# Turning h and the attention output by DMA in place of TensorE, in a two-block graph network kernel

## The chip, the cores and the metric

The kernel runs on one core of a Trainium2 chip. The metric is the device time of one execution in microseconds. Each core has a matrix engine (TensorE, PE in the rows), three engines for element-wise work (VectorE or DVE, ScalarE or ACT, GpSimd or POOL), and SyncE (SP), which here issues the DMAs. Every engine works through its own instructions in their order; they wait for one another by semaphores. On-chip memory is SBUF, and PSUM with its eight banks, into which TensorE writes.

## The reference

The input x has 128 graphs of 128 nodes with 384 features, adj one 128x128 matrix of zeros and ones for each graph. Two blocks follow each other, each on a normalised input and with a residual:

```
h = relu(layernorm(x))
two layers of:                                    # digcn
    a    = softmax(h h^T / sqrt(384));  delta = a * adj;  attn = delta / sum(delta)
    ctx  = (attn*upper) (h Wl + bl) + diag(attn) (h Ws + bs) + (attn*lower) (h Wr + br)
    h    = relu(layernorm(ctx) * ln_w + ln_b)
x = x + h
h = relu(layernorm(x))
q, k, v = h Wq, h Wk, h Wv + bv                   # 12 heads of 32
a = softmax(q k^T * scale + adj);  o = a v
x = x + o Wo + bo
```

## The kernel before

**Tiling.** One graph is one tile: 128 nodes on the partitions, 384 features along them, as three chunks of 128 (C = 3). Every float32 operand of a product is split into two f16 halves, high and low, and a product is three matmuls (`three`, L1068): high by high, high by low, low by high. A product over features needs h with features on the partitions, so h is turned: three 128x128 blocks for each half.

**The three turns of h and the one of o.** s = 0 is the input of layer 0, s = 1 that of layer 1, s = 2 that of the attention block. VectorE makes h_nat (`normalise` L671, or `shift` L769 for s = 1), TensorE turns its three blocks into a PSUM bank (`transposes`, L1074, a transpose being recorded as a matmul with the identity), ScalarE takes the high half out of PSUM with a ReLU (`hT_hi_of`, L494), VectorE the low half (`hT_lo_of`, L683). The attention output o_nat goes the same way (`transpose_o`, `oT_hi_of`, `oT_lo_of`) ahead of `project_out`. The probabilities are turned differently: ScalarE and GpSimd write both halves into prob_hl (`probs_hi`, `probs_lo`), and SP issues one DMA transpose per group of heads (`turn_probs`, L329), four per graph, into pT.

**The rest of a layer.** `graph_scores` makes h h^T; ScalarE's `graph_exp` its exponentials; `attn_sides` and `soft_diagonal` weigh them by adj; `node_values` makes the three products with Wl, Ws, Wr, `side_values` and `self_copy` take them out of PSUM; `weigh_values` applies the attention; `digcn_ctx`, `total`, `total_squared`, ScalarE's `squares_of`, `digcn_var`, GpSimd's `rstd_of`, `digcn_scale` and `shift` are the layer's normalisation, in this order of dependence.

**The rest of the attention.** `project_qk`, `qk_hi`, `qk_lo`, `head_scores` on TensorE and then on VectorE, `shift_top`, `head_exps`, `probs_hi`, `probs_lo`, `turn_probs`, `weigh_by_probs`, `inverse_sums`, `inverse_kept`, `head_outputs`, the turn of o, `project_out`, `output`, `store`.

**Order.** A software pipeline runs over the graphs (`run_pipeline`, L290): step t works on the newest graph t and, in later stages, on the graphs before it; `t.back(n)`, written g1 to g5, is the graph n steps older. Each engine has its order of one step written out by hand (`step`, on SP, GpSimd, ScalarE, VectorE and TensorE), and follows it strictly. Most tiles exist once, so a writer of the next graph also waits for the last reader of the graph before. In TensorE's step the lines with `pe.wait_ge` hold back a product until its PSUM bank has been read. Before the change `weigh_values(0, t)` and `shift(0, t)` stand near the end of a step, and `transposes(1, ...)` and `graph_scores(1, ...)` of the same graph at the beginning of the next one.

Of the kernel before, what the change touches and what calls it, by code (L numbers as in the profile page):

```python
# [91 lines left out]
def two_gnn_blocks(nc, x, adj, w_digcn, b_digcn, ln_w, ln_b, w_mha, bv, bo, out):  # L92
# [11 lines left out]
    with ExitStack() as ctx:  # L104
# [49 lines left out]
        hT_hi = [sb(f"hT_hi{s}", [128, C, 128], F16) for s in range(3)]  # L154
        hT_lo = [sb(f"hT_lo{s}", [128, C, 128], F16) for s in range(3)]
# [42 lines left out]
        oT_hi = sb("oT_hi", [128, C, 128], F16)  # L198
        oT_lo = sb("oT_lo", [128, C, 128], F16)
# [4 lines left out]
        u_ps = [banks[7][:, 0:128], banks[0][:, 0:128]]  # L204
        adjT_ps, expT_ps = banks[3][:, 0:128], banks[4][:, 0:128]
        val_ps = [(banks[0], banks[4], banks[7]), (banks[5], banks[3], banks[6])]
        ctx_ps = [banks[0], banks[4]]
        t_ps = {0: banks[0][:, 0:D], 1: banks[0][:, 0:D], 2: banks[2][:, 0:D]}
        q_ps, k_ps, v_ps = banks[0], banks[3], banks[2]
        s_ps = [banks[7], banks[5], banks[1], banks[6]]  # L210
        pv_ps = banks[1][:, 0:H * (HD + 1)]
        oT_ps = banks[7][:, 0:D]
        wo_ps = banks[4][:, 0:D]
# [15 lines left out]
        tr_done = [sem(f"tr_done{s}") for s in range(3)]  # L229
# [6 lines left out]
        pv_done, oT_done, wo_done = sem("pv_done"), sem("oT_done"), sem("wo_done")  # L236
# [20 lines left out]
        squares_made = [sem(f"squares_made{l}") for l in range(L)]  # L257
        hT_hi_made = [sem(f"hT_hi_made{s}") for s in range(3)]
# [31 lines left out]
        def run_pipeline(eng, step):  # L290


            first, last = 3, B // 2
# [6 lines left out]
            for pair in range(last, last + 2):  # L300
                for parity in range(2):
                    step(Graph(pair, parity, B - 1))
# [3 lines left out]
        def _(sp):  # L306
# [21 lines left out]

            def turn_probs(r, g):  # L329
# [5 lines left out]
                else:  # L335
# [3 lines left out]
                                       prob_hl[:, r].rearrange("p a c m -> p (a c m)")).then_inc(probs_turned[r], 16)  # L339

# [16 lines left out]
            def step(t):  # L357
                g1, g2, g3, g4 = t.back(1), t.back(2), t.back(3), t.back(4)
                if t.exists():
                    if not t.first():  # L360
                        load_x(t)
                    if not t.first():
                        load_adj(t)
                if g3.exists():
                    turn_probs(3, g3)
                    turn_probs(1, g3)
                    turn_probs(0, g3)
                    turn_probs(2, g3)
                if g4.exists():
                    store(g4)  # L370
# [7 lines left out]
        def _(pool):  # L378
# [28 lines left out]
            def scale_adj(g):  # L407

                pool.wait_ge(adj_loaded[g.parity], g.loads())
                if g.back(1).begun():  # L410
                    pool.wait_ge(score_made[0], g.back(1).done())
# [31 lines left out]
            def step(t):  # L443
                g1, g2, g3, g4 = t.back(1), t.back(2), t.back(3), t.back(4)
                if g3.exists():
                    residual_and_bias(g3)
                if g2.exists():
                    scale_adj(g2)
                if g4.exists():
                    v_lo_of(g4)  # L450
                if t.exists():
                    rstd_of(0, t, ln0_step[2])
                    diagonal_adj(t)
                if g1.exists():
                    self_bias(1, g1)
                if g3.exists():
                    probs_lo(3, g3)
                if g2.exists():
                    rstd_of(3, g2, res_step[3])
                if g3.exists():  # L460
                    probs_lo(2, g3)
                if g1.exists():
                    rstd_of(2, g1, ctx_var_made[1])
                if g3.exists():
                    probs_lo(1, g3)
                if t.exists():
                    self_bias(0, t)
                if g3.exists():
                    probs_lo(0, g3)
                if t.exists():  # L470
                    rstd_of(1, t, ctx_var_made[0])
# [13 lines left out]
        def _(act):  # L485
# [8 lines left out]
            def hT_hi_of(s, g, last_read):  # L494

                act.wait_ge(tr_done[s], g.done())
                if g.back(1).begun():
                    act.wait_ge(last_read, g.back(1).done())
                act.activation(hT_hi[s][:, :, :], t_ps[s].rearrange("p (c n) -> p c n", c=C), ACT.Relu).then_inc(hT_hi_made[s], 1)  # L499
# [64 lines left out]
            def oT_hi_of(g):  # L564
                act.wait_ge(oT_done, g.done())
                if g.back(1).begun():
                    act.wait_ge(wo_done, g.back(1).done())
                act.activation(oT_hi[:, :, :], oT_ps.rearrange("p (c n) -> p c n", c=C), ACT.Copy).then_inc(oT_hi_made, 1)
# [7 lines left out]
            def step(t):  # L576
                g1, g2, g3, g4 = t.back(1), t.back(2), t.back(3), t.back(4)
                if g4.exists():
                    score_sums(3, g4)
                if g1.exists():  # L580
                    hT_hi_of(1, g1, val_done[1][SELF])
                if g3.exists():
                    score_sums(1, g3)
                    head_exps(1, g3)
                if g1.exists():
                    graph_exp(1, g1)
                if g3.exists():
                    probs_hi(1, g3)
                if g1.exists():
                    self_copy(1, g1)  # L590
                if g3.exists():
                    head_exps(3, g3)
                if t.exists():
                    hT_hi_of(0, t, val_done[0][SELF])
# [745 lines left out]
```

## Time and profile before

| | |
|---|---|
| median of 3 runs | 3041.59 us (3039.66 to 3046.52) |
| the profiled execution | 3024.52 us, its span 3022.8 us |
| mean granted TensorE clock | 0.992 |
| TensorE, VectorE, ScalarE, GpSimd busy | 93%, 91%, 65%, 46% of the span |
| DMA queue of SP | 24.2% of the time of 16 DMA engines |
| DMA transposes | 512 of pT, 2.7 us to landing in the median |

The first 75 us of the span prepare the weights; then the pipeline runs to the end. Busy shares are of one profiled execution. A line number is that of the kernel before. In a timeline the first number is the start in us from the beginning of the span, the second the duration; where a row stands for several instructions in a row, xN gives how many. Matmuls overlap, so the distance from one start to the next is what a product takes of TensorE, not the duration.

### The profile page before, as it was taken

What the parts mean: (1) busy time and instruction counts of PE and PEld (TensorE: products, weight loads), DVE (VectorE), ACT (ScalarE), POOL (GpSimd) and SP (SyncE); (2) the same over time, 40 slices, a digit from 0 to 9 for tenths busy, and PEclk for the clock granted to TensorE, in tenths of its full rate; (3) what the DMA queues carried; (4) which work ended last, traced back from release to release, by engine and by line L of the source; (5) the groups of instructions that cost most, each with busy time, mean ns of one, the idle gap of its engine ahead of it and who ended that gap; (6) DMA issues with size and microseconds to landing.
All of it is one profiled execution on the core that took longest, in us unless ns stands there. A gap on an engine that the chain in (4) does not pass through costs nothing. (4 is left out here: it accounts for less than half of the span.)

```text
span 3022.8 us, 95931 instructions
## 1 busy us (share of the span) xinstructions
PE 2824.5 (93%) x30464; PEld 1967.8 (65%) x30464; DVE 2753.5 (91%) x10706; ACT 1965.4 (65%) x7307; POOL 1394.7 (46%) x1809
## 2 busy tenths in 40 slices
PE   0899999999999999999999999999999999999996
PEld 0566666666666666666666666666666666666664
DVE  7699999999999999999999999999999999999995
ACT  1366666666666666666666666666666666666665
POOL 0244444444444444444444444444454444444443
PEclk9999999999999999999999999999999999999997
DMA  3122222222222222222222222222222222222222
GB/s 117 19 55 53 57 56 52 57 56 52 60 53 52 60 53 54 58 53 55 59 53 53 60 52 53 60 50 55 60 53 54 58 53 54 58 53 55 57 53 53
DMA packets 471375, 168.12 MB, mean 56 GB/s; under 512 B 416816, under 2 KB 471344, under 8 KB 471344
## 3 DMA queue, kind: packets, MB, share of 16 engines
q1 hardware_dynamic: 470624, 167.73, 24.2%
q8 instruction: 15, 0.25, 0.0%
q14 instruction: 16, 0.13, 0.0%
q10 hardware_dynamic: 720, 0.01, 0.0%
HBM read 41.83 MB, written 25.17 MB: 22 GB/s over the span
## 5 line engine op out<-in xcount | busy, mean ns | idle before, releaser
L1070 PE MATMUL bank<-wd_hi,hT_hi 128*128 128x384 f16 x2304 | 753.4, 327 | 0.0
L1071 PE MATMUL bank<-wd_lo,hT_hi 128*128 128x384 f16 x2304 | 753.2, 327 | 0.0
L1072 PE MATMUL bank<-wd_hi,hT_lo 128*128 128x384 f16 x2304 | 753.0, 327 | 0.0
L538 ACT ACTIVATE score_junk<-score_neg 128x128 f32<-128x128 f32 x1536 | 452.7, 297 | 248.0 <-DVE top_neg L839 247.5
L528 ACT ACTIVATE prob<-score_neg,shifted_top 128x128 f32<-128x128 f32 x1536 | 499.5, 389 | 94.7 <-DVE shifted_top L780 94.7
L433 POOL TENSOR_TENSOR prob_hl<-prob,prob_hl 128x384 f16<-128x384 f32 x512 | 497.9, 973 | 118.4 <-ACT prob_hl L562 118.4
L398 POOL TENSOR_TENSOR rstd<-var,half_neg 128x1 f32<-128x1 f32 x512 | 312.8, 611 | 348.3 <-DVE var L796 267.3
L839 DVE CUSTOM_DVE_ANT_0 score_neg<-bank,adj_s,scl 128x128 f32<-128x128 f32 x1536 | 438.5, 346 | 1.2 <-issue 1.1
L1070 PE MATMUL bank<-hT_hi,wm_hi 128*128 128x128 f16 x2304 | 395.7, 220 | 2.5 <-DVE hT_lo L686 2.5
L1071 PE MATMUL bank<-hT_lo,wm_hi 128*128 128x128 f16 x2304 | 395.7, 220 | 0.0
L1072 PE MATMUL bank<-hT_hi,wm_lo 128*128 128x128 f16 x2304 | 395.6, 220 | 0.0
L1110 PE MATMUL bank<-val,sides 128*128 128x386 f32 x1024 | 384.1, 497 | 0.0
L499 ACT ACTIVATE hT_hi<-bank 128x384 f16<-128x384 f32 x384 | 188.5, 491 | 274.4 <-PE bank L1078 271.6
L1078 PE MATMUL bank<-ident,h_nat 128*128 128x128 f32 x1152 | 205.1, 287 | 169.3 <-DVE h_nat L676 151.8
L1072 PEld LDWEIGHTS bank<-wd_hi,hT_lo 128*128 128x128 f16 x2304 | 226.0, 98 | 150.2 <-issue 1.9
L1071 PEld LDWEIGHTS bank<-wd_lo,hT_hi 128*128 128x128 f16 x2304 | 226.1, 98 | 126.7 <-issue 1.5
L1070 PEld LDWEIGHTS bank<-wd_hi,hT_hi 128*128 128x128 f16 x2304 | 226.1, 98 | 125.4 <-issue 1.7
L404 POOL TENSOR_TENSOR self_val<-self_raw,bd 128x384 f32<-128x384 f32 x256 | 255.7, 999 | 110.4 <-ACT self_raw L546 110.4
L426 POOL TENSOR_TENSOR x_bo<-x,bo_b 128x384 f32<-128x384 f32 x128 | 128.3, 1003 | 358.7 <-DVE out_sb L789 358.7
L538 ACT ACTIVATION_READ_ACCUMULATOR score_junk<-score_neg 128x1 f32 x1536 | 288.6, 188 | 0.0
L1078 PEld LDWEIGHTS bank<-ident,h_nat 128*128 128x128 f32 x1152 | 119.8, 141 | 234.0 <-issue 177.2
L756 DVE SCALAR_TENSOR_TENSOR val<-bank,bd 128x384 f32<-128x384 f32 x512 | 258.2, 545 | 10.8 <-PE bank L1072 10.8
(155 smaller groups left out, 7650.7 us busy)
## 6 DMA issues: line engine op xcount, KB each, us to landing
x_in<-in_x SPq DMA_DIRECT2D x128, 192.0 KB, 2.4
out<-out_sb SPq DMA_DIRECT2D x128, 192.0 KB, 1.9
adj_in<-in_adj SPq DMA_DIRECT2D x128, 64.0 KB, 1.8
pT<-prob_hl SPq DMA_TRANSPOSE x512, 2.7
wd_raw<-in_w_digcn SPq DMA_DIRECT2D x6, 576.0 KB, 7.9
wm_raw<-in_w_mha SPq DMA_DIRECT2D x4, 576.0 KB, 11.0
bd<-in_b_digcn SPq DMA_DIRECT2D x6, 192.0 KB, 8.5
lnw<-in_ln_w SPq DMA_DIRECT2D x2, 192.0 KB, 8.1
```

The costliest lines, as they stand in the source:

```text
L398: pool.tensor_tensor(rstd[s][:, :], var2[s][:, :], half_neg[:, :], ALU.pow).then_inc(rstd_made[s], 1)
L404: pool.tensor_tensor(self_val[l][:, :], self_raw[l][:, :], bd[:, l, SELF, :], ALU.add).then_inc(self_made[l], 1)
L433: pool.tensor_tensor(prob_hl[:, r, 1], prob[:, r], prob_hl[:, r, 0], ALU.subtract).then_inc(prob_lo_made[r], 1)
L528: ins = act.activation(prob[:, r, c, :], score_neg[:, r, c, :], ACT.Exp, bias=shifted_top[:, r, c:c + 1], scale=-1.0)
L538: ins = act.activation(score_junk[:, r, c, :], score_neg[:, r, c, :], ACT.Copy, accum_out=score_sum[:, r, c:c + 1])
L756: dve.scalar_tensor_tensor(val[l][:, side, 0:D], val_ps[l][w][:, 0:D], VAL_SCALE, bd[:, l, w, :], ALU.mult, ALU.add).then_inc(val_made[l][ ...
L839: ins = dve.tensor_tensor_reduce(score_neg[:, r, c, :], s_ps[r][:, c * 128:(c + 1) * 128], adj_s[:, :], s_scale_neg, HIGHEST, ALU.add, ALU ...
L1070: pe.matmul(out_ap, a_hi, b_hi, start=first, stop=False)
L1071: pe.matmul(out_ap, a_hi, b_lo, start=False, stop=False)
L1072: return pe.matmul(out_ap, a_lo, b_hi, start=False, stop=last)
L1078: ins = pe.transpose(t_ps[s][:, c * 128:(c + 1) * 128], h_nat[s][:, c * 128:(c + 1) * 128], ident[:, :])
L1110: ins = pe.matmul(ctx_ps[l][:, 0:D + 2], sides[l][:, side, :], val[l][:, side, :], start=side == 0, stop=side == 1)
```

## The change

h and o are split into halves where they stand, in SBUF with nodes on the partitions (h_split, o_split), and SP turns both halves with one DMA transpose each: `turn_h` for s = 0, 1, 2 and `turn_o`, each of [128, 2 x 384] f16 like the turns of the probabilities. The transposes on TensorE go, with the PSUM banks they used, and the banks are assigned anew. TensorE waits for h_turned and o_turned where it waited for the low halves. Every tile still exists once. The order of the step is new on all five engines, and the pipeline is one stage longer: `project_out`, `output` and `store` now belong to g5. The diff, without the removed orders and most of TensorE's waits for banks:

```diff
-        hT_hi = [sb(f"hT_hi{s}", [128, C, 128], F16) for s in range(3)]
-        hT_lo = [sb(f"hT_lo{s}", [128, C, 128], F16) for s in range(3)]
+        h_split = [sb(f"h_split{s}", [128, 2, D], F16) for s in range(3)]
+        hT = [sb(f"hT{s}", [128, 2, C, 128], F16) for s in range(3)]
+        hT_hi, hT_lo = [hT[s][:, 0] for s in range(3)], [hT[s][:, 1] for s in range(3)]
+        o_split = sb("o_split", [128, 2, D], F16)
+        oT = sb("oT", [128, 2, C, 128], F16)
...
+        u_ps = [banks[4][:, 0:128], banks[0][:, 0:128]]
+        adjT_ps, expT_ps = banks[5][:, 0:128], banks[2][:, 0:128]
+        val_ps = [(banks[1], banks[7], banks[3]), (banks[6], banks[7], banks[3])]
+        ctx_ps = [banks[7], banks[2]]
+        q_ps, k_ps, v_ps = banks[6], banks[2], banks[1]
+        s_ps = [banks[6], banks[4], banks[0], banks[5]]
+        pv_ps = banks[5][:, 0:H * (HD + 1)]
+        wo_ps = banks[5][:, 0:D]
...
+            def turn_h(s, read_last, g):
...
+                sp.wait_ge(hT_lo_made[s], ready)
+                sp.dma_start_transpose(hT[s][:, :, :, :].rearrange("p a c n -> p (a c) n"),
+                                       h_split[s][:, :, :].rearrange("p a d -> p (a d)")).then_inc(h_turned[s], 16)
...
-            def hT_hi_of(s, g, last_read):
...
+            def h_hi_of(s, made, g):
...
+                act.activation(h_split[s][:, 0, :], h_nat[s][:, :], ACT.Relu).then_inc(hT_hi_made[s], 1)
...
-            def hT_lo_of(s, g):
+            def h_lo_of(s, g):
...
+                dve.scalar_tensor_tensor(h_split[s][:, 1, :], h_nat[s][:, :], 0.0, h_split[s][:, 0, :],
+                                         ALU.max, ALU.subtract).then_inc(hT_lo_made[s], 1)
...
-            def transposes(s, made, g):
...
-            def transpose_o(g):
```

The new orders of a step, read off the added lines (a name stands for its call; on TensorE the waits that the prediction speaks of stand in brackets):

```
SP      store g5, load_x t, turn_probs(0) g4, turn_h(1) g1, turn_probs(2) g4, turn_probs(1) g4,
        load_adj t, turn_h(0) t, turn_o g4, turn_probs(3) g3, turn_h(2) g2
GpSimd  rstd_of(2) g2, probs_lo(0) g4, self_bias(0) g1, residual_and_bias g3, rstd_of(1) g1, probs_lo(2) g4,
        rstd_of(0) t, probs_lo(1) g4, v_lo_of g4, rstd_of(3) g2, scale_adj g2, probs_lo(3) g3, self_bias(1) g1,
        diagonal_adj t
ScalarE graph_exp(0) g1, head_exps(0) g4, squares_of(1) g2, head_exps(1) g4, probs_hi(0) g4, probs_hi(1) g4,
        self_copy(0) g1, head_exps(2) g4, score_sums(3) g4, squares_of(0) g1, score_sums(2) g4, v_hi_of g4,
        qk_hi(0) g3, qk_hi(1) g3, h_hi_of(1) g1, probs_hi(2) g4, head_exps(3) g3, probs_hi(3) g3, h_hi_of(0) t,
        graph_exp(1) g1, score_sums(0) g3, h_hi_of(2) g2, self_copy(1) g1, o_hi_of g4, score_sums(1) g3
VectorE total_squared(1) g2, soft_diagonal(0) g1, digcn_var(1) g2, rest_of_total(0) g1, digcn_scale(1) g2,
        attn_sides(0) g1, side_values(0, 0) g1, side_values(0, 1) g1, output g5, shift(1) g2, digcn_ctx(0) g1,
        total(0) g1, total_squared(0) g1, residual g2, digcn_var(0) g1, residual_sums g2, digcn_scale(0) g1,
        shift(0) g1, mean_var_of(3) g2, qk_lo(1) g3, h_lo_of(1) g1, qk_lo(0) g3, input_sums t, mean_var_of(0) t,
        pad_kept g4, outer_var(0) t, head_scores(3, 2, 0) g3, outer_var(3) g2, shift_top(3) g3, soft_max g1,
        head_scores(1) g3, shift_top(0) g3, normalise(0) t, side_values(1, 1) g1, soft_max_scaled g1,
        shift_top(1) g3, h_lo_of(0) t, normalise(3) g2, soft_diagonal(1) g1, side_values(1, 0) g1,
        attn_sides(1) g1, inverse_sums g4, h_lo_of(2) g2, inverse_kept g4, head_outputs g4, v_biased g3,
        top_not_zero g3, o_lo_of g4, digcn_ctx(1) g1, shift_top(2) g3, rest_of_total(1) g1, total(1) g1, adj_sides t
TensorE project_out g5 [o_turned], weigh_values(0) g1, project_qk(0) g3 [h_turned 2], project_qk(1) g3,
        head_scores g3 [qk_lo_made 0 and 1], project_v g3, graph_scores(1) g1 [h_turned 1],
        node_values(1, RIGHT) g1, node_values(1, LEFT) g1, weigh_by_probs g4 [probs_turned], transpose_exp g1,
        node_values(1, SELF) g1, weigh_values(1) g1, transpose_adj t, graph_scores(0) t [h_turned 0],
        node_values(0, LEFT) t, node_values(0, SELF) t, node_values(0, RIGHT) t
```

## Rows read from the trace of the kernel before

**Rows 1.** The page, busy time of each engine, its share and its instructions:

```profile
PE 2824.5 (93%) x30464; PEld 1967.8 (65%) x30464; DVE 2753.5 (91%) x10706; ACT 1965.4 (65%) x7307; POOL 1394.7 (46%) x1809
```

**Rows 2.** Timeline of VectorE, 1500 to 1530: start, duration, line, operation, out<-in [idle before]:

```profile
1501.98 0.28 DVE L741 TENSOR_SCALAR weighted_sum<-bank,weighted_sum,scl 128x1 f32<-128x1 f32 x1 [0.67 <-PE bank L1110]
1502.19 0.61 DVE L766 SCALAR_TENSOR_TENSOR ctx_sb<-self_val,row,bank 128x384 f32<-128x384 f32 x1
...
1503.62 0.21 DVE L796 TENSOR_SCALAR var<-squares,weighted_sum 128x1 f32<-128x1 f32 x1
...
1504.74 0.62 DVE L802 SCALAR_TENSOR_TENSOR ln_t<-ctx_sb,rstd,lnw 128x384 f32<-128x384 f32 x1
...
1506.25 0.55 DVE L776 TENSOR_TENSOR h_nat<-ln_t,lnb 128x384 f32<-128x384 f32 x1
...
1524.36 0.28 DVE L741 TENSOR_SCALAR weighted_sum<-bank,weighted_sum,scl 128x1 f32<-128x1 f32 x1 [0.67 <-PE bank L1110]
```

**Rows 3.** Who waited for whom, whole span: total us, times, longest:

```profile
PE bank L1078 <- DVE h_nat L676: 151.8, 129, 67.8
...
DVE weighted_sum L741 <- PE bank L1110: 87.9, 128, 1.7
...
DVE q_lo L820 <- ACT q_hi L554: 53.8, 126, 1.6
```

**Rows 4.** Timeline of TensorE, 1500 to 1515.3, the first matmul of each product:

```profile
1500.33 1.54 PE L1110 MATMUL bank<-val,sides 128*128 128x386 f32 x4
1501.71 0.49 PE L1155 MATMUL bank<-ident,o_nat 128*128 128x128 f32 x3
1502.03 0.22 PE L1070 MATMUL bank<-hT_hi,wm_hi 128*128 128x128 f16 x1
...
1505.05 0.33 PE L1070 MATMUL bank<-wm_hi,oT_hi 128*128 128x384 f16 x1
...
1506.61 0.24 PE L1136 MATMUL bank<-k_hi,q_hi 32*128 32x128 f16 x4
...
1507.44 0.52 PE L1078 MATMUL bank<-ident,h_nat 128*128 128x128 f32 x3
1507.80 0.33 PE L1070 MATMUL bank<-wm_hi,hT_hi 128*128 128x384 f16 x1
...
1509.27 0.22 PE L1070 MATMUL bank<-hT_hi 128*128 128x128 f16 x1
...
1509.77 0.33 PE L1070 MATMUL bank<-wd_hi,hT_hi 128*128 128x384 f16 x1
...
1514.16 0.27 PE L1103 MATMUL bank<-ident,e_u 128*128 128x128 f32 x1
...
1514.27 0.18 PE L1070 MATMUL bank<-v_hi,pT 128*128 128x33 f16 x1
...
1515.18 0.31 PE L1078 MATMUL bank<-ident,h_nat 128*128 128x128 f32 x1
```

**Rows 5.** Groups by line and form, whole span: busy us, mean ns | idle before:

```profile
L562 ACT ACTIVATE prob_hl<-prob 128x384 f16<-128x384 f32 x512 | 262.0, 512 | 0.3
...
L686 DVE SCALAR_TENSOR_TENSOR hT_lo<-bank,hT_hi 128x384 f16<-128x384 f32 x384 | 212.4, 553 | 15.6 <-ACT hT_hi L499 6.1
...
L676 DVE TENSOR_SCALAR h_nat<-x,mean_var,rstd 128x384 f32<-128x384 f32 x128 | 60.8, 475 | 0.9 <-POOL rstd L398 0.9
```

**Rows 6.** The chain that ended last, near its end: start, us, what:

```profile
3008.58 1.21 SPq L338
3009.90 2.75 DMA pT<-prob_hl
```

**Rows 7.** DMA issues of the page: count, KB each, median us to landing:

```profile
out<-out_sb SPq DMA_DIRECT2D x128, 192.0 KB, 1.9
```

**Rows 8.** Windows in the drain: length, busy of PE, PEld, DVE, ACT, POOL, clock, DMA:

```profile
2965.00:2970.00 5.00, 1.74 (x9) 0.70 (x7) 3.82 (x14) 4.56 (x18) 3.73 (x5) 1.00 0.20 39
2970.00:2974.00 4.00, 3.00 (x31) 3.03 (x32) 1.95 (x5) 0.92 (x3) 0.95 (x1) 0.57 0.84 86
```

More of the change, by code:

```diff
@@ L257, in two_gnn_blocks @@
         squares_made = [sem(f"squares_made{l}") for l in range(L)]
+        h_turned = [sem(f"h_turned{s}") for s in range(3)]
         hT_hi_made = [sem(f"hT_hi_made{s}") for s in range(3)]
@@ L290, in run_pipeline @@
         def run_pipeline(eng, step):
-            first, last = 3, B // 2
+            first, last = 4, B // 2
             for pair in range(first):
@@ L299, in run_pipeline @@
                     step(Graph(pair, parity, B - 1))
-            for pair in range(last, last + 2):
+            for pair in range(last, last + 3):
                 for parity in range(2):
@@ L885, in step @@
             def step(t):
-                g1, g2, g3, g4 = t.back(1), t.back(2), t.back(3), t.back(4)
+                g1, g2, g3, g4, g5 = t.back(1), t.back(2), t.back(3), t.back(4), t.back(5)
+                if g2.exists():
+                    total_squared(1, g2)
+                if g1.exists():
+                    soft_diagonal(0, g1)
+                if g2.exists():
+                    digcn_var(1, g2)
+                if g1.exists():
+                    rest_of_total(0, g1)
+                if g2.exists():
+                    digcn_scale(1, g2)
@@ new lines, in step @@
+                if g1.exists():
+                    attn_sides(0, g1)
+                    side_values(0, 0, g1)
+                    side_values(0, 1, g1)
+                if g5.exists():
+                    output(g5)
+                if g2.exists():
+                    shift(1, g2)
+                if g1.exists():
+                    digcn_ctx(0, g1)
+                    total(0, g1)
+                    total_squared(0, g1)
+                if g2.exists():
+                    residual(g2)
@@ new lines, in step @@
+                if g1.exists():
+                    digcn_var(0, g1)
+                if g2.exists():
+                    residual_sums(g2)
+                if g1.exists():
+                    digcn_scale(0, g1)
+                    shift(0, g1)
+                if g2.exists():
+                    mean_var_of(3, res_step[1], res_step[2], g2)
+                if g3.exists():
+                    qk_lo(1, g3)
+                if g1.exists():
+                    h_lo_of(1, g1)
+                if g3.exists():
+                    qk_lo(0, g3)
@@ L902, in step @@
[L902 to L915 removed]
+                    shift_top(0, g3)
@@ L1072, in three @@
                 return pe.matmul(out_ap, a_lo, b_hi, start=False, stop=last)
-            def transposes(s, made, g):
-                pe.wait_ge(made, g.done())
-                for c in range(C):
-                    ins = pe.transpose(t_ps[s][:, c * 128:(c + 1) * 128], h_nat[s][:, c * 128:(c + 1) * 128], ident[:, :])
-                ins.then_inc(tr_done[s], 1)
             def graph_scores(l, g):
@@ L1150, in weigh_by_probs @@
                 ins.then_inc(pv_done, 1)
-            def transpose_o(g):
-                pe.wait_ge(o_step[2], g.done())
-                for c in range(C):
-                    ins = pe.transpose(oT_ps[:, c * 128:(c + 1) * 128], o_nat[:, c * 128:(c + 1) * 128], ident[:, :])
-                ins.then_inc(oT_done, 1)
             def project_v(g):
```

498 lines of the change are left out of this document (221 added, 277 removed).

## The prediction

> **What bounds the kernel now.** I read the page's busy row first: TensorE is busy 93% of the span and VectorE 91% [rows 1]. Two engines that close to full say that the rest of the question is one of order: the period of the loop, and who waits in it. The period comes from the timeline of VectorE: `total` of layer 0 (L741) starts at 1501.98 and again at 1524.36, so one graph takes 22.38 us [rows 2]. The view of waits then says what is slack in those 22.38 us [rows 3]. VectorE waits in two places in every graph: 87.9 / 128 = 0.69 us for `weigh_values(0)` and 53.8 / 126 = 0.43 us for q_hi. Its own work is therefore 22.38 - 1.12 = 21.26 us. TensorE waits for h_nat only, (151.8 - 67.8) / 128 = 0.66 us (the 67.8 is the start-up). So both engines set the period together, and no change can win more than about 1.1 us of 22.38 while VectorE's work stays what it is.
>
> **What is removed.** TensorE loses twelve 128x128 transposes per graph. From start to start three of them take 0.36 us (1507.44 to 1507.80) and those of the attention output 0.32 (1501.71 to 1502.03) [rows 4], so 3 x 0.36 + 0.32 = 1.40 us of TensorE. VectorE and ScalarE lose nothing: the low half of h, now made from SBUF, has two tensor inputs like `shift`, which took 0.55 us [rows 2], and the old hT_lo out of PSUM took 553 ns; ScalarE's copy to f16 from SBUF took 512 [rows 5]. I take 0.55 and 0.51. The bounds for the new `h_lo_of` are 0.47, what the single-input `normalise` takes [rows 5], and 0.62, the two inputs and a scalar of `digcn_scale` [rows 2]; four such instructions (three of h, one of o) are worth -0.3 to +0.3 us of VectorE per graph, and VectorE turns out not to be the bound.
>
> **What is added.** Four more DMA transposes per graph, on SP's queue, of the same shape as the four for the probabilities. Their cost is shown at the end of the run, where nothing hides it: SP spends 1.21 us to issue one, and 2.75 us more pass until it has landed [rows 6]. With the steps between, 4.07 us go by from the start of the issue until TensorE may read. SP's issue time, 8 x 1.21 us and three plain transfers, is far under a period, so the queue's capacity is no bound; its order can be.
>
> **The order, walked.** In the new step one dependence decides. TensorE does `weigh_values(0, g1)` near the start of the step, and later in the same step, for the same graph, `graph_scores(1, g1)`. Between them lies the whole tail of layer 0 and now a turn. I count from the start of `weigh_values(0, g1)`.
>
> VectorE may start `digcn_ctx(0)` at 1.65 (1500.33 to 1501.98, a wait that TensorE ended [rows 2 to 4]). From ctx to `digcn_var` took 1.43 us [rows 2]; the new order puts `total`, `total_squared` and `residual` there, by the lengths in the same timeline some 1.55, so 3.20. From var to `digcn_scale` took 1.12 (GpSimd's rstd lies between), and now only `residual_sums` stands there, so that latency is not shortened: 4.32. Scale takes 0.62 and `shift` waits for it: 5.0. Shift 0.55, then ScalarE's `h_hi_of(1)` 0.51, then `h_lo_of(1)` 0.55, with some 0.05 for each hand-over: 6.75. Then SP 0.08 and the turn 4.07: **10.9 us**.
>
> What TensorE has to do in that time [rows 4]: `weigh_values(0)` 1.38, both `project_qk` 3.02 (1502.03 to 1505.05), `head_scores` some 0.6 (its interval to the next is 0.83 with a wait in it), `project_v` 1.47: 6.5 us. It is not even continuous. `head_scores` waits for `qk_lo(0)`, which VectorE now does after `h_lo_of(1)`, so it starts at about 7.3, with TensorE idle since 4.4 (2.9 us); `project_v` ends at 9.4, and TensorE is idle again until 10.9 (1.5 us).
>
> From `graph_scores(1)` to the next `weigh_values(0)` TensorE's order holds: two times `graph_scores` 0.50 each, three `node_values` of layer 1 and three of layer 0 at 4.39 / 3 = 1.463 each (1509.77 to 1514.16), `weigh_by_probs` 0.91, two single transposes 0.11 each, `weigh_values(1)` 1.38, and `project_out` 1.47, nine matmuls like `project_v`: 13.8 us. Sum 10.9 + 13.8 = 24.7.
>
> Two other turns come close behind. `h_lo_of(0, t)` ends on VectorE some 3.5 us after `graph_scores(1)` starts (`soft_max` waits for those scores, then `head_scores(1)` 0.85, `normalise`, `side_values`), and its turn lands 4.1 us later, when TensorE has done 7.4 us of work: 0 to 0.4 us late. `turn_o(g4)` is issued behind it and lands about when `project_out` wants it (0 to 0.4 late); `turn_probs(3)` and `turn_h(2)` are queued behind `turn_o` in SP, and would land some 0.5 us before `project_qk` needs them in the next step. I take 0.2 for the two: a period of **24.9 us**, 2.52 more than before.
>
> VectorE, with 21.3 us of work, idles some 3.6 us in it. Of its waits the two seen before go, and new ones come: at `digcn_scale(0)` for rstd, and at `soft_max` for the late scores. That TensorE is relieved by 1.40 us buys nothing, because it stands still for 4.4.
>
> Sum: 128 x 2.52 = 323 us. The last graph passes its turns one after another with nothing beside them; one turn with its split took 3.02 us from shift to scores before (1506.25 to 1509.27) and takes 5.9 now, so three or four of them add some 10 us. Together +333. The profiled execution took 3024.52 us with a span of 3022.8, the median of the runs is 3041.59, so 17 us lie between; the difference is put on the median: 3041.6 + 333 = **3375 us**. The likeliest case has its own range from a period of 24.3 to 25.6, which is 3295 to 3465.
>
> **Rivals.**
> *A turn costs no more than a plain transfer.* The rows speak against it: the same shape took 1.21 + 2.75 us, while a store of out_sb, also 192 KB, lands in 1.9 [rows 6, 7]. With no issue time at all that would be 1.9, with as much as a turn's 3.1; at 2.3, nearer to the first, the h of layer 1 would be there at 6.75 + 0.08 + 2.3 = 9.1, and TensorE would come to it only at 9.4, after its wait for `qk_lo(0)`. Period 9.4 + 13.8 = 23.2, still slower: 0.8 x 128 + 10, 3155 us. The Trainium skill (Advanced Engine Details and Errata, X-Bar Transpose (TRN2)) states that transpose DMAs on trn2 are as fast as regular ones; by that rule this rival would be the forecast, and the trace disagrees with it in latency, by 3.96 us against about 2.3. Chance 0.11.
>
> *The clock falls.* TensorE would have two gaps per step, 2.9 and 1.5 us, with 2.1 us of work between them. In the drain of the profile a stretch of 5 us with 1.74 us of work at full clock was followed by 4 us at a granted 0.57, close to the lower level of 1.2 GHz [rows 8]. Against it: the work before that drop was mostly transposes, and the work between my gaps is matmuls. If it came in every step for about as long, 3 to 4 us at 1.2 GHz in place of 2.4 cost half their length, 1.5 to 2 us: a period of 26.4 to 26.9, 3570 to 3635 us. The Trainium skill (TensorE: Matmul & The Clock Gate, the rules under Why this matters for your kernels) warns of idle gaps of TensorE between bursts for this reason; the drop just named agrees. Chance 0.13, and dips in some of the steps would lengthen the likeliest case by less.
>
> *The other side: VectorE alone sets the period.* With 1.40 us taken off TensorE, its 20.2 us fit under VectorE's 21.3, and if the new order hides every turn, both waits of VectorE go: -1.12 x 128 + 10 = -133, 2908 us. The place that decides is again `weigh_values(0)` to `graph_scores(1)`: it must take no more than 21.3 - 13.8 = 7.5 us, where the chain through VectorE and ScalarE alone, with no turn at all, takes 6.75. So a turn would have to be usable 0.7 us after its source is ready; no row shows one under 3.96. Even at 8.6 us there it would be no change. Chance 0.07 for faster, 0.03 for no change.
>
> **How the numbers follow.** Likeliest 0.66, clock 0.13, plain-transfer latency 0.11, the other side 0.07, no change 0.03. Leaving out about 1 in 10 below (the other side and no change) and most of the clock's case above, the range is 3110 to 3530 us. A time within 0.2% of before (6 us) can't be told from no change; faster 0.07, same 0.03, slower 0.90.
>
> **What would show it.** In the loop of the new profile TensorE should be busy some 82% (20.3 of 24.9 us) and VectorE some 85%, with L741 of layer 0 about 24.9 us apart. The waits of TensorE should show some 2.9 us per graph before `head_scores`, put down to VectorE's q_lo, and some 1.5 us before `graph_scores(1)`, put down to the DMA transpose of h. VectorE should wait about 0.8 us at `soft_max`, and a DMA transpose should still take 1.21 us to issue and 2.7 to land. The forecast is wrong if the scores of layer 1 start under 9.5 us after `weigh_values(0)`, if TensorE's wait there goes to something other than the turn or q_lo, or if the granted clock in the loop is well below full.

## The result, and the profile after

The changed kernel takes 3202.43 us (median of 4 runs, 3199.58 to 3204.55) against 3040.62 for the kernel before, measured beside it: 1.053 times as long, 95% interval 1.051 to 1.055, +162 us. The forecast was slower by 333 us. The side came out; the size is half of what was forecast, and of the two waits of TensorE that the forecast named only one came.

The page after, its busy row and three of its DMA issues (count, KB each, median us to landing), to be set beside [rows 1, 7]:

```profile
PE 2707.2 (85%) x28928; PEld 1866.9 (58%) x28928; DVE 2766.0 (86%) x10706; ACT 1924.4 (60%) x7307; POOL 1467.0 (46%) x1809
...
x_in<-in_x SPq DMA_DIRECT2D x128, 192.0 KB, 2.5
out<-out_sb SPq DMA_DIRECT2D x128, 192.0 KB, 1.9
...
hT<-h_split SPq DMA_TRANSPOSE x384, 2.8
```

TensorE lost the 12 transposes per graph (30464 to 28928 instructions) and 117 us of work, and has more time in which it stands still. Both engines fell from over 90% to 85 and 86%: a loss of order, not of work.

The one line that runs once per graph, VectorE's write of out_sb, between 500 and 2700 us of the span, tells the mean period. After:

```profile
L817 DVE SCALAR_TENSOR_TENSOR out_sb<-bank,scl,x_bo x92: 616/618/619, 509.9 to 2684.5; 128x384 f32<-128x384 f32 x92
```

The same line of the kernel before:

```profile
L789 DVE SCALAR_TENSOR_TENSOR out_sb<-bank,scl,x_bo x97: 616/618/619, 513.5 to 2684.1; 128x384 f32<-128x384 f32 x97
```

(2684.5 - 509.9) / 91 = 23.90 us after, (2684.1 - 513.5) / 96 = 22.61 before. The periods of the experiments are worked out in the same way, each from its own profile. So a graph costs 1.29 us more, 128 x 1.29 = 165 us of the 175.0 by which the spans differ (3197.8 and 3022.8); about 10 us are fill and drain.

Waits of the kernel after, whole span, TensorE's and then VectorE's (total us, times, longest), against [rows 3]:

```profile
PE bank L1156 <- DVE q_lo L848: 339.7, 128, 2.9
PE bank L1097 <- DMA hT<-h_split: 87.5, 7, 67.7
PE bank L1097 <- DVE top_neg L867: 24.1, 60, 0.4
...
DVE out_sb L817 <- PE bank L1099: 125.0, 128, 6.0
DVE ln_t L830 <- POOL rstd L432: 94.3, 256, 0.7
```

TensorE waits 339.7 / 128 = 2.65 us per graph at `head_scores` (L1156) for q_lo. It waits for a turn of h only 7 times in the whole run, six times in the first 282 us and once at 3124: between these two no turn is late. The last line but one is a wait that the forecast didn't have: VectorE waits 125.0 / 128 = 0.98 us per graph for `project_out`, ahead of its write of out_sb.

Two steps of TensorE's timeline after, from `weigh_values(0)` (L1130, "b" from here on) over `head_scores` (L1156) to `graph_scores(1)` (L1097, "g"), against [rows 4]:

```profile
1513.12 1.46 PE L1130 MATMUL bank<-val,sides 128*128 128x386 f32 x4
1520.18 0.29 PE L1156 MATMUL bank<-k_hi,q_hi 32*128 32x128 f16 x4 [2.58 <-DVE q_lo L848]
1523.60 0.22 PE L1097 MATMUL bank<-hT 128*128 128x128 f16 x1
...
1537.31 1.46 PE L1130 MATMUL bank<-val,sides 128*128 128x386 f32 x4
1544.53 0.24 PE L1156 MATMUL bank<-k_hi,q_hi 32*128 32x128 f16 x4 [2.75 <-DVE q_lo L848]
1547.18 0.23 PE L1097 MATMUL bank<-hT 128*128 128x128 f16 x1 [0.40 <-DVE top_neg L867]
```

Windows of the same two steps (length, TensorE's busy time, granted clock as a share of 2.4 GHz, DMA share, GB/s), cut at `head_scores`, `project_v` and g:

```profile
1520.10:1521.20 1.10, 1.02 (x36) 0.50 0.43 87
1521.20:1523.60 2.40, 2.40 (x16) 0.61 0.64 124
1523.60:1537.30 13.70, 13.70 (x125) 1.00 0.38 77
...
1544.50:1545.15 0.65, 0.62 (x37) 1.00 0.04 8
1545.15:1547.18 2.03, 1.64 (x16) 1.00 0.84 166
1547.18:1560.90 13.72, 13.71 (x123) 1.00 0.40 80
```

The steps are of two kinds. In the first, the clock falls to its lower level (0.50, 1.2 GHz) by the end of the wait for q_lo; `head_scores` and `project_v` take 3.4 us, and g is at b + 10.48. In the second the clock holds, `project_v` ends early, and g waits 0.40 us for VectorE to read the scores of group 2 (it writes top_neg there), whose bank it needs: b + 9.87. The waits above count 60 steps of the second kind. From g to the next b TensorE works without a pause, 13.71 and 13.72 us at full clock. (9.87 + 10.48) / 2 + 13.71 = 23.89: this is the period.

### The profile page after: what moved, and what is told of

It is laid out like the page before. It is cut to its first block, busy times and chain, and to the rows that moved or that the text cites. A ratio compares the mean times of both kernels' runs of the same rounds, so it can differ in the third digit from the quotient of the medians.

```text
span 3197.8 us, 94382 instructions
## 1 busy us (share of the span) xinstructions
PE 2707.2 (85%) x28928; PEld 1866.9 (58%) x28928; DVE 2766.0 (86%) x10706; ACT 1924.4 (60%) x7307; POOL 1467.0 (46%) x1809
## 4 chain that ended last, share of the span: by engine, by line
PE 64%; DVE 15%; issue 9%; POOL 7%; ACT 2%; DMA 1%; DVEq 1%; SPq 0%; POOLq 0%; ACTq 0%
PE bank L1097 18%; PE bank L1098 18%; PE bank L1099 18%; PE bank L1130 5%; POOL x_bo L460 5%; PE bank L1156 4%; DVE ln_t L830 3%; DVE out_sb L817 2%; DVE h_nat L804 2%; POOL rstd L432 2%; ACT h_split L532 2%; DVE score_neg L867 2%; DVE q_lo L848 2%; DVE h_split L720 1%; DMA hT<-h_split 1%
## 5 line engine op out<-in xcount | busy, mean ns | idle before, releaser
L1097 PE MATMUL bank<-wd_hi,hT 128*128 128x384 f16 x2304 | 753.5, 327 | 0.0
L1098 PE MATMUL bank<-wd_lo,hT 128*128 128x384 f16 x2304 | 753.3, 327 | 0.0
L1099 PE MATMUL bank<-wd_hi,hT 128*128 128x384 f16 x2304 | 752.9, 327 | 0.0
L1098 PE MATMUL bank<-hT,wm_hi 128*128 128x128 f16 x2304 | 394.6, 220 | 0.0
L1097 PE MATMUL bank<-hT,wm_hi 128*128 128x128 f16 x2304 | 394.6, 220 | 0.0
L1099 PE MATMUL bank<-hT,wm_lo 128*128 128x128 f16 x2304 | 394.6, 220 | 0.0
L1156 PE MATMUL bank<-k_hi,q_hi 32*128 32x128 f16 x1536 | 95.0, 255 | 339.7 <-DVE q_lo L848 339.7
L1130 PE MATMUL bank<-val,sides 128*128 128x386 f32 x1024 | 375.2, 488 | 0.6 <-DVE val L784 0.6
L552 ACT ACTIVATE square_junk<-ctx_sb 128x384 f32<-128x384 f32 x256 | 132.3, 517 | 305.2 <-DVE ctx_sb L794 305.2
L1099 PEld LDWEIGHTS bank<-wd_hi,hT 128*128 128x128 f16 x2304 | 226.1, 98 | 150.2 <-issue 2.0
L1097 PEld LDWEIGHTS bank<-wd_hi,hT 128*128 128x128 f16 x2304 | 230.6, 100 | 125.4 <-issue 1.7
L1098 PEld LDWEIGHTS bank<-wd_lo,hT 128*128 128x128 f16 x2304 | 226.1, 98 | 126.5 <-issue 1.5
L1156 PEld LDWEIGHTS bank<-k_hi,q_hi 32*128 32x128 f16 x1536 | 54.5, 110 | 358.3 <-DVE q_lo L848 184.5
L532 ACT ACTIVATE h_split<-h_nat 128x384 f16<-128x384 f32 x384 | 199.8, 520 | 98.3 <-DVE h_nat L708 61.1
## 6 DMA issues: line engine op xcount, KB each, us to landing
wm_raw<-in_w_mha SPq DMA_DIRECT2D x4, 576.0 KB, 10.9
```

What stands on the lines that cost most here:

```text
L1097: pe.matmul(out_ap, a_hi, b_hi, start=first, stop=False)
L1098: pe.matmul(out_ap, a_hi, b_lo, start=False, stop=False)
L1099: return pe.matmul(out_ap, a_lo, b_hi, start=False, stop=last)
L1130: ins = pe.matmul(ctx_ps[l][:, 0:D + 2], sides[l][:, side, :], val[l][:, side, :], start=side == 0, stop=side == 1)
L1156: ins = pe.matmul(s_ps[r][:, c * 128:(c + 1) * 128], q[rows, c, :], k[rows, c, :], start=start, stop=stop)
```

## Experiments

Three theories. **A**: the path from b over VectorE's tail of layer 0, q_lo, `head_scores`, `project_v` to g sets the period, with a turn of 2.8 us that is not late. **B**: the forecast's turn of 4.07 us. **C**: what costs is TensorE's clock alone. Ratios are to the kernel before, timed beside each; its median was 3018 to 3041 us, so ratios are compared, not times. The rows of waits are those of the stretch 1000 to 2000, and so are the means of a place in the step.

**k1_two_turns.** A second turn of the same h, into a tile that nobody reads, ahead of `turn_h(1)`:

```diff
                 sp.wait_ge(hT_lo_made[s], ready)
+                if s == 1:
+                    sp.dma_start_transpose(spare[:, :, :, :].rearrange("p a c n -> p (a c) n"),
+                                           h_split[s][:, :, :].rearrange("p a d -> p (a d)")).then_inc(spare_turned, 16)
```

> The changed kernel with one more turn of the same h (into a spare tile) issued just ahead of the turn of h for layer 1, so that this lands 1.21 to 1.3 us later. Theory A (order): a turn is there 2.8 us after its issue starts, 9.2 us after weigh_values(0) starts, while TensorE comes to the scores of layer 1 only at 9.9 (held by head_scores(2) on VectorE) or 10.5 (steps with a slow clock); so the delay costs 0 to 0.6 us per step, some 0.35 on average: 3202 + 45 = 3247 us. Theory B (late turn, as in the prediction): the turn is what the scores wait for, and the whole delay is paid: 3202 + 1.25 x 128 = 3360 us.

Measured 1.0865 (1.0847 to 1.0883), +0.67 us per step by the out_sb line. TensorE's waits:

```profile
PE bank L1161 <- DVE q_lo L853: 106.8, 40, 2.8
PE bank L1102 <- DMA hT<-h_split: 26.7, 24, 1.4
```

A turn that comes 1.26 us later (SP's next issue) is late in 24 of 40 steps, by 1.1 us in the mean. It isn't the full 1.26 of B, and more than A's 0.35: the turn had a slack, but only about 0.6 us (1.26 - 0.67) and not the 0.9 that A took.

**k2_v_first.** `project_v` ahead of `head_scores`, so that TensorE has its 1.47 us of work while it waits for q_lo:

```diff
+                    project_v(g3)
...
                     head_scores((0, 1, 2, 3), g3)
...
-                    project_v(g3)
```

> The changed kernel with project_v ahead of head_scores on TensorE, so that its 1.47 us lie in the time in which TensorE waits for q_lo. Theory A (order): the scores of layer 1 then wait for head_scores(2) of VectorE in every step, 9.9 us after weigh_values(0) in place of 9.9 and 10.5 in turn: a period of 23.6, 3202 - 38 = 3164 us. Theory B (late turn): nothing changes, 3202. Theory C (the clock is what costs): the two gaps stay, the clock keeps falling, 3202 or more.

Measured 1.1256 (1.1238 to 1.1275), period 25.58, granted clock 0.898: A and B are far off, and only C's open "3202 or more" allows it, without having said how. TensorE's waits:

```profile
PE bank L1097 <- DVE top_neg L867: 77.0, 39, 2.0
PE bank L1156 <- DVE q_lo L848: 47.2, 39, 1.3
```

TensorE's windows in the same run, g at 1511.05:

```profile
1505.00:1508.40 3.40, 2.27 (x25) 1.00 0.52 116
1508.40:1511.00 2.60, 0.68 (x36) 0.97 0.67 131
1511.00:1514.00 3.00, 2.95 (x16) 0.50 0.43 83
```

The waits are about as long in sum as in the changed kernel (124 against 120 us in 1000), but split in two, 1.2 and 2.0 us per step. The second now stands right before g, and the clock is low in the 3 us after it, in which g and `node_values` stand: work that nothing hides. In the changed kernel the low clock fell on `head_scores` and `project_v`, which had some slack behind them: the 0.40 us that g otherwise waits.

**k3_warm.** The changed kernel's order, with `project_v` once more, as filling, ahead of `head_scores` (its first result is overwritten by the second):

```diff
+                    project_v(g3, False)
...
                     head_scores((0, 1, 2, 3), g3)
...
                     project_v(g3)
```

> The changed kernel with project_v run twice, once ahead of head_scores as filling (its result is made again by the second), so that the clock has no reason to fall. It prices the slow clock alone: if the clock costs 0.6 us in every second step, as the trace reads, the clock is back at 0.99, project_v takes 1.47 in each step, and the time is 3202 - 38 = 3164 us, as with project_v first. If the clock costs nothing, 3202. If it costs more than the trace shows (theory C), under 3150.

Measured 1.0414 (1.0396 to 1.0433), clock 0.991. TensorE does 1.47 us more work per graph and the kernel gets faster: the period goes from 23.90 to 23.52, so the clock's falls cost 0.38 us per step, 49 us over the 128 graphs (by the ratios, 1.053 to 1.041, some 35 us). C is right in that, and only in that: with the clock full, some three quarters of the loss remain.

**k4_v_first_2_first.** k2, and VectorE reads the scores of group 2 first, whose bank g needs:

```diff
-                    head_scores(3, g3)
                     head_scores(2, g3)
+                    head_scores(3, g3)
                     head_scores(0, g3)
```

> project_v ahead of head_scores, and VectorE does head_scores(2) first of its four. Theory A (order): then the turn of h, at 9.2 to 9.3 us after weigh_values(0), is the last wait ahead of the scores of layer 1, period 9.3 + 13.7 = 23.0: 3202 - 0.85 x 128 = 3093 us, still slower than before. Theory B (late turn, 10.9): no gain, 3202.

Measured 1.0578 (1.0553 to 1.0604). TensorE's waits:

```profile
PE bank L1097 <- DMA hT<-h_split: 66.0, 42, 1.6
```

Here the turn is what g waits for, as forecast, because all else was moved out of its way. One step of it, b and g of TensorE:

```profile
1493.45 1.46 PE L1130 MATMUL bank<-val,sides 128*128 128x386 f32 x4
...
1502.92 0.22 PE L1097 MATMUL bank<-hT 128*128 128x128 f16 x1 [1.56 <-DMA hT<-h_split]
```

And SP's issue of that turn:

```profile
1500.05 1.21 SPq L338 DMA_TRANSPOSE hT<-h_split  x1
```

From the start of the issue to the use 1502.92 - 1500.05 = 2.87 us go by, and g is at b + 9.47, in the other kind of step at 9.30, about where A had put it. The period is 23.90 all the same, for A's 23.0: in every second step the clock is low behind g (0.954 in the mean), and takes back what the order gave.

**after_again and k7_warm_2_first.** The changed kernel once more, beside the next three, and k3 with k4's order of the scores:

> The changed kernel itself, as the reference for the runs beside it: 1.053 of before within 0.003, some 3190 to 3205 us.

> The filled variant (project_v twice, the first pass as filling) and VectorE does head_scores(2) first. With the clock held, only the order is left. Theory A (order, a turn 2.8 us after its issue): the scores of layer 1 start at 9.3 us after weigh_values(0), where project_v ends (7.2 + 0.6 + 1.5) and the turn lands; period 9.3 + 13.7 = 23.0, that is 0.5 under the filled variant: 1.041 - 0.024 = 1.017 of before, 3090 us. Theory B (late turn, 10.9): no gain over the filled variant, 1.041 or more. Theory C (the clock is all that costs): the filled variant has the clock back already, so no gain either.

The changed kernel again 1.0534 (1.0514 to 1.0555). k7 1.0244 (1.0224 to 1.0264), period 23.22. Its only wait of TensorE:

```profile
PE bank L1156 <- DVE q_lo L848: 51.7, 43, 1.3
```

No turn is waited for, with g at b + 9.49 (1502.08 to 1511.57 in its timeline) and 9.33 in the next step. B would have it at 10.9 or later: B falls. Clock (0.38) and bank (0.30) together are half of the 1.29. But g stands in k7 where it stands in k4, which waits for the turn: `project_v` ends when the turn comes, and one of the two coming earlier would not move g.

**k5_h1_pe.** The h of layer 1, the one on the path, turned by TensorE again (three transposes into bank 3, halves made from PSUM as before), the rest by DMA, scores of group 2 first:

```diff
-                    turn_h(1, val_done[1][SELF], g1)
...
+                    pe.wait_ge(val_made[0][1], g1.done())
+                    transposes_1(g1)
...
-                    pe.wait_ge(h_turned[1], g1.turned())
+                    pe.wait_ge(hT_lo_made[1], g1.done())
                     graph_scores(1, g1)
```

> One part undone: the h of layer 1 is turned by TensorE again, in the wait that it has there anyway (after project_qk, ahead of head_scores), its halves taken out of PSUM by ScalarE and VectorE after qk_lo(0); head_scores(2) first. h of layers 0 and 2 and o stay on DMA. Theory A (order): the path is shift 5.2, transposes to 6.0, high half 6.5, low half 7.1; head_scores start at 6.3, project_v ends at 8.4, head_scores(2) at 8.2, so the scores of layer 1 start at 8.4 and the period is 8.4 + 13.7 = 22.1, if VectorE (21.3 of work) keeps up: 22.1 to 22.6, 0.99 to 1.01 of before. Theory C (the clock): the gaps shrink to 0.8 and 0.7, the clock is full, same forecast. If the turn of layer 1 were not on the path, the time would stay at 1.03 to 1.05.

Measured 1.0248 (1.0228 to 1.0267), period 23.29: not the way back to before, and the same as k7, which turns by DMA. TensorE's waits:

```profile
PE bank L1115 <- DVE h_nat L815: 37.1, 43, 0.9
PE bank L1173 <- DVE q_lo L859: 25.3, 43, 0.6
PE bank L1108 <- DVE top_neg L878: 15.0, 43, 0.5
```

The wait is spread over three places, each for VectorE. A's 22.1 to 22.6 is missed. Without the DMA turn g does come earlier than in k7, at b + 9.05 in the mean in place of 9.39, but from g to the next b 14.24 us go by in place of 13.82, and why isn't shown. So turning this h by TensorE gains nothing in sum; that its turn by DMA costs nothing can't be read from that.

**k6_order.** All turns by DMA; the order laid anew to take TensorE's waits away: `project_out` behind b, `project_v` ahead of `head_scores`, `attn_sides(0)` ahead of `digcn_scale(1)`, `output` behind `digcn_var(0)`, both qk_lo behind h_lo, scores of group 2 first, x1 doubled, SP's turns in another order, ScalarE's `h_hi_of(1)` ahead of `qk_hi(1)`, GpSimd's `rstd_of(1)` ahead of `residual_and_bias`. Its core:

```diff
-                    project_out(g5)
                     weigh_values(0, g1)
+                    project_out(g5)
...
+                    project_v(g3)
...
                     head_scores((0, 1, 2, 3), g3)
-                    project_v(g3)
```

> All turns by DMA, but another order and x1 twice: project_out and project_v lie between weigh_values(0) and head_scores, output after digcn_var(0), qk_lo after h_lo(1), head_scores(2) first, turn_h(2) ahead of turn_o in SP's queue. Theory A (order): TensorE works without a gap to 7.9 us after weigh_values(0), the turn lands at 9.3, then 12.2 us of work and some 0.25 of waiting for side_values: period 21.8, 0.975 of before, 2960 us, with VectorE's 21.3 us as the next bound. If the remaining gap of 1.3 us ahead of the scores of layer 1 lets the clock fall (theory C), up to 2 us per step more, 1.06. Theory B (late turn, 10.9): period 10.9 + 12.4 = 23.3, 1.04.

Measured 1.0533 (1.0512 to 1.0553), period 23.89, clock 0.947: no gain. TensorE's waits:

```profile
PE bank L1097 <- DVE top_neg L868: 51.9, 42, 1.3
PE bank L1156 <- DVE k_lo L849: 37.2, 42, 1.0
```

Its waits are 2.1 us per step in place of 2.9, but they are k2's pair again (0.9, then 1.2 right ahead of g), and in 25 of 42 steps the work after g begins at the lower clock.

**k8_full, k9_third, k10_none.** VectorE's order around b laid anew (`attn_sides(0)` ahead of `digcn_scale(1)`, the residual ahead of `digcn_ctx(0)`, its sums ahead of `digcn_var(0)`, x1 doubled), scores of group 2 first; k8 with all of `project_v` as filling, k9 with a third of it, k10 with none. The cut of k9 against k8:

```diff
+                n = C if count else 1
-                for c in range(C):
+                for c in range(n):
```

> Changed kernel with project_v run twice (once as filling ahead of head_scores, 1.47 us) and head_scores(2) first on VectorE, as in k7_warm_2_first (ratio 1.024), and VectorE's order laid anew around weigh_values(0): attn_sides(0) ahead of digcn_scale(1), the residual ahead of digcn_ctx(0), its sums ahead of digcn_var(0), x1 kept twice. The path from weigh_values(0) to q_lo gets shorter by the residual's 0.47 us and by up to 0.5 us of waits. Theory A (the in-order path weigh_values - VectorE - head_scores - graph_scores sets the step, a turn takes 2.8 us): TensorE's filling ends at b+6.8, so the step falls from 23.2 to about 22.6 us, ratio about 1.00 (0.99 to 1.01). Theory B (the turn takes 4.07 us): graph_scores waits for its turn, no gain over 1.024. Theory C (the clock alone costs): the clock is at 0.99 already, so no gain over 1.024.

> k8_full with only the first third of project_v as filling (3 matmuls, 0.49 us in place of 1.47). Theory A: the filling ends at b+5.8, head_scores then waits for q_lo at about b+6.2, a gap of some 0.4 us; step about 22.1 us, ratio 0.98 (0.97 to 1.00). Theory B: graph_scores waits for its turn, 1.02 or above. Theory C: a gap of 0.4 us costs no clock, so the clock stays at 0.99 and it is not slower than k8_full.

> k8_full with no filling at all: the order laid anew alone, TensorE's order that of the changed kernel. The gap ahead of head_scores is about 0.9 us (project_qk ends at b+5.3, q_lo at b+6.2) where it was 2.65 us in the changed kernel. Theory A: as k9_third, ratio 0.98 (0.97 to 1.00). Theory C: if a gap of 0.9 us takes the clock down in every second step as the 2.65 us did, 1.2 us in 2 steps, ratio 1.00 to 1.01 with a granted clock under 0.97; if not, as k9_third. Theory B: 1.02 or above.

Measured 1.0295 (1.0263 to 1.0327), 1.0596 (1.0565 to 1.0627) and 1.0756 (1.0724 to 1.0788), periods 23.17, 23.89 and 24.32: no gain over k7, and then worse with every bit of filling that goes. TensorE's only wait in k8:

```profile
PE bank L1157 <- DVE q_lo L848: 51.4, 43, 1.3
```

The same of k9:

```profile
PE bank L1157 <- DVE q_lo L848: 91.2, 42, 2.3
```

And of k10:

```profile
PE bank L1157 <- DVE q_lo L848: 109.1, 41, 2.8
```

A's ratios (0.98 to 1.00) are missed three times. B's (no gain, 1.02 or above) came out as numbers and without its wait: no turn is waited for. A was wrong in one thing: `head_scores` was to come at b + 6.2 and comes at 7.22 (1499.65 to 1506.87 in k8), where k7 has 7.23. The time that VectorE saved became a wait. VectorE's timeline of k8 at `digcn_var(0)` and `digcn_scale(0)`:

```profile
1502.76 0.20 DVE L824 TENSOR_SCALAR var<-squares,weighted_sum 128x1 f32<-128x1 f32 x1
...
1503.62 0.62 DVE L830 SCALAR_TENSOR_TENSOR ln_t<-ctx_sb,rstd,lnw 128x384 f32<-128x384 f32 x1 [0.56 <-POOL rstd L432]
```

Scale comes at b + 3.97, as in the changed kernel (1513.12 to 1517.10, 3.98): from ctx over ScalarE's squares, VectorE's var and GpSimd's rstd it is a chain of latencies, and less work on VectorE doesn't shorten it. With the path the same, the three differ by the filling, and so by the gap, alone: 1.2 us per step leaves the clock full (0.990), 2.2 brings 0.955, and 2.7 brings 0.934. The gap of k10 is no longer than the changed kernel's, but k10 is 0.42 us per step slower: between 1000 and 2000 us the clock falls in 31 of its 41 steps, in place of 21 of 42, and in 10 of them it is still low behind g, which never happens in the changed kernel. Windows of one such step of k10, from `head_scores` at 1517.13 on, g at 1521.06:

```profile
1517.00:1518.00 1.00, 0.87 (x36) 0.50 0.29 60
1518.00:1520.00 2.00, 2.00 (x18) 0.50 0.84 163
1520.00:1523.00 3.00, 3.00 (x17) 0.50 0.35 68
```

**k11_work.** Real work as filling: `project_out` (in bank 7) between `project_qk` and `head_scores`, its output made behind the scores; `attn_sides(0)` and `side_values(0)` ahead of `digcn_scale(1)`, both qk_lo ahead of `h_lo_of(1)`, scores of group 2 first, x1 doubled. Its core on TensorE:

```diff
-                    project_out(g5)
                     weigh_values(0, g1)
...
                     project_qk(1, g3)
+                    project_out(g5)
                     head_scores((0, 1, 2, 3), g3)
```

> The changed kernel with real work in place of filling: project_out (1.47 us) moves from ahead of weigh_values(0) into the gap between project_qk and head_scores, into a bank of its own kind (7), its output written by VectorE after the head scores and stored later; VectorE's order laid anew (attn_sides and side_values of layer 0 ahead of digcn_scale(1), q_lo and k_lo ahead of h_lo(1), head_scores(2) first), x1 kept twice, x1_bo made later on GpSimd. Theory A (a turn takes 2.8 us, the in-order path sets the step): head_scores starts at b+6.0 behind project_out without a gap, the turn of h of layer 1 lands at b+9.1, and from graph_scores(1) to the next b 12.2 us are left in place of 13.7; step 21.3 us by TensorE, about 22 us by VectorE's 21.26 us of work and its waits, ratio 0.98 (0.96 to 1.00). Theory B (the turn takes 4.07 us): graph_scores(1) at b+10.3, step 22.5 us, ratio 1.00. Theory C (the clock): one gap of about 1 us is left ahead of graph_scores(1); if the clock falls behind it, as in k2_v_first, the 12.2 us after it become 13 to 14 and the ratio is 1.00 to 1.04 with a granted clock under 0.96.

Measured 1.0788 (1.0770 to 1.0806), period 24.39, with the clock at 0.990. TensorE's waits:

```profile
PE bank L1091 <- DMA hT<-h_split: 42.5, 41, 1.1
PE bank L1150 <- DVE k_lo L847: 37.7, 41, 1.0
PE bank L1124 <- DVE sides L749: 28.2, 41, 0.8
PE bank L1113 <- DVE o_nat L904: 19.4, 41, 0.5
```

All theories missed. C falls as the whole cause: only k1 and k2 have a higher ratio than this kernel, and its clock is full. With 1.47 us less for TensorE between g and b, VectorE doesn't keep up: TensorE waits 3.1 us per step in four places, three of them for VectorE. The fourth is the wait of g for the turn, which the forecast had: `shift(0)` starts at b + 5.5 in place of 4.6, and the turn is there at 10.5. That VectorE's order is at fault (it stands 1.2 us per step ahead of the second `side_values`, for TensorE) is read from this profile and wasn't tried further. None of the kernels beats the one before.

## Why the forecast had the side right and the size wrong

**The step that failed is the turn's 4.07 us**, the term that put g at b + 10.9. I added the issue of 1.21 us to the 2.75 us of the transfer because the chain shows one behind the other [rows 6]. They belong to two turns. SP's queue in the kernel before, over that stretch:

```profile
3004.85 6.28 SPq L338 DMA_TRANSPOSE pT<-prob_hl  x4
```

Four turns are issued within 6.28 us; the last issue of 1.21 us ends at 3004.85 + 6.28 = 3011.13, so it starts at 3009.9, which is where the 2.75 us start. The 1.21 us at 3008.58 are the third turn's issue, for which the queue was busy. A turn takes 2.75 us with its issue. In the kernel after, SP's issue of a turn of o in the drain, and the matmul that waited for it:

```profile
3132.51 1.21 SPq L362 DMA_TRANSPOSE oT<-o_split  x1
...
3135.39 0.48 PE L1097 MATMUL bank<-wm_hi,oT 128*128 128x384 f16 x1 [3.73 <-DMA oT<-o_split]
```

3135.39 - 3132.51 = 2.88 us from the start of the issue to the use, hand-over included, in place of 4.07; in the loop k4 shows 2.87, at the very wait that the forecast had named. The Trainium skill (Advanced Engine Details and Errata, X-Bar Transpose (TRN2)) has transposing DMAs as fast as plain ones. I had set that aside because of the 3.96 us. The measured 2.8 lies 0.3 above the plain load of x_in of the same 192 KB (2.5) and 0.9 above the store (1.9), so the rule was nearer than my reading of the chain.

**What became of the sum.** With 2.88 us and the measured end of h_lo, 6.34 for 6.75, the turn is there at b + 9.3 and isn't last. Next late, as the working had it, is `project_v`'s end at 9.4; the measured g is at 9.87 and 10.48, by two things which I hadn't priced there: the bank shared with group 2's scores (0.40 in one kind of step) and the low clock (1.2 in the other: `head_scores` and `project_v` take 3.42 us there and 2.24 at full clock). So the period is 23.90 for 24.9: 0.72 less at g in the mean, 0.2 less for the later turns, which are never late, and 0.09 less from g to b (13.71 for 13.8). A second, smaller miss is the base: the one interval of 22.38 us [rows 2] stands for a mean of 22.61, as steps of 22.4 us alternate with longer ones. 128 x (1.00 + 0.23) = 157 of the 171 us by which the forecast was too high; the rest is that the profiled execution of the kernel before, 3024.5 us, lies 16 us under its median and that of the changed kernel 3 us.

**What held.** The chain on VectorE: ctx at 1.68 (1.65), var 3.11 (3.20), scale 3.98 (4.32), end of h_lo 6.34 (6.75), from var on a little early at each link. `head_scores` at 7.06 and 7.22 (7.3), its wait 2.65 us (2.9), put down to q_lo. Fill and drain leave 10 us (10), but in part by luck: the forecast had them from 2.9 us more for each of three or four turns, and 1.2 of these rest on the 4.07. That the relief of TensorE buys nothing, since it stands still in the same step. VectorE's new wait for rstd at `digcn_scale` came, 94.3 / 128 = 0.74 us per graph over both layers.

**What didn't come.** The wait ahead of g for a turn, 1.5 us: what is left of it, 0.40, goes to VectorE's reading of the scores, one of the signs that the forecast had named against itself; another, the clock, came in half of the steps. VectorE's 0.8 us at `soft_max`, which hung on that wait, didn't come either.

**The rivals.** The one with a turn as quick as a plain transfer came closest in time, 3155 us with 23.2; its mechanism, the turn already there when TensorE comes to g after its wait for q_lo, is the one that ran, and the rest of the way to 23.90 is bank and clock. The clock's rival came in about half of the steps, in the shadow of other waits, at 0.38 us per step (k3) and not the 1.5 to 2 it forecast; k2 shows its full price, one swap away: 25.58 - 23.52 = 2.06 us over k3, which has g at the same place in the step (b + 9.8 in the mean). The side on which VectorE alone sets the period needed 7.5 us from b to g; the changed kernel takes 10.2 in the mean, and k7 still 9.4.

**The other 0.61, and what stays open.** Clock and bank explain 0.68 of the 1.29 us (k7). The rest lies between b and g. One step of the kernel before, cut at g (length, TensorE's busy time, clock, DMA share, GB/s):

```profile
1500.33:1509.27 8.94, 8.79 (x120) 1.00 0.40 88
1509.27:1522.71 13.44, 13.21 (x121) 1.00 0.14 34
```

The same of k7:

```profile
1502.08:1511.57 9.49, 8.19 (x113) 1.00 0.38 89
1511.57:1525.42 13.85, 13.85 (x124) 1.00 0.43 86
```

In the mean b to g takes 8.83 us before and 9.39 in k7, and g to the next b 13.77 and 13.82. Before the change TensorE waits for no other engine between b and g, since `project_out` and six of the twelve transposes stand there [rows 4]; the new order takes both away, 6.5 us of work are left, and the path through the other engines ends at 9.3 to 9.5, once by way of q_lo, `head_scores` and `project_v`, once by way of h_lo and the turn. That this path is what costs is argued from these stretches: no run made it shorter with a gain. k8 left both ends where they were, k5 took the turn out and lost behind g what it won, k6 and k11 put products back into the stretch and made the path longer (g at 10.4 and 10.5). An order that keeps TensorE at work from b to g without lengthening that path wasn't found.

## What to carry to other kernels

In a chain of waits look whether the queue's step belongs to the transfer that follows or to the one issued before it; the timeline of the queue tells, and the price of a transfer is best read where one was issued alone. Taking work off an engine that shares the bound buys nothing if the new order puts a path through the other engines, longer than the work beside it, between two of its own products: walk that path first. And in these runs an idle gap of TensorE had two prices, its length and the lower clock after it: 0.38 us per step ahead of work with slack (the changed kernel against k3), 2.06 ahead of work without (k2 against k3).

## What I had not expected of the hardware

Filling made kernels faster: 1.47 us of useless matmuls per graph bring 0.38 us (k3), because the granted clock goes from 0.957 to 0.991. And a lower sum of waits can cost clock: k6, with 2.1 us per step in two gaps, is granted 0.947, the changed kernel, with 2.9 us of which 2.65 in one gap, 0.957, and k8, with a single gap of 1.2, 0.990. k11, with 3.1 us in four gaps of 0.5 to 1.0, is granted 0.990 as well.
